# Layer 1 of a graph network: old message sums enter PSUM by an identity product instead of being added on VectorE

## The diff under test

Ahead of a block's four products TensorE no longer clears `ps_m`: it multiplies the identity with the sums so far (two fp32 products of 2 x 136 = 272 columns each), so that the window in PSUM starts from them. The four slots are added there as before, and ScalarE copies the finished window back to `message_sum` at the start of the next step. VectorE's add goes away, and with it the loads of base numbers on VectorE; TensorE and ScalarE load them instead. TensorE's identity product waits for the copy of the block before and, in the step in which a node tile is rescaled, for the rescaling.

```diff
+def carry_window(pe, m, ps, sums, base, width):
+    for half in range(U // 2):
+        pe.matmul(ps[:, 2 * half:2 * half + 2, 0:width], m.ident[:], sums[:, 2 * half:, :][:, bass.ds(base, 2), :],
+                  start=True, stop=False, skip_group_check=True)
...
         @block.scalar
...
+                if b == B - 1 and off + B > LAG + 1:
+                    first = max(w - 1, 0)
+                    count = min(w - 1 + B, NB) - first
+                    values = numbers(nc, act, m.base_i, first, count, g.NT - 1)
+                    bases.update({first + k: v for k, v in enumerate(values)})
+                if 0 <= w - 1 < NB:
+                    act.wait_ge(summed_m, w)
+                    act.copy(m.message_sum[:, bass.ds(bases[w - 1], U), :], ps_m[:, :, 0:W]).then_inc(kept, 1)
                 if off + 1 < NB:
                     copy_turned(j + 1, off + 1)
...
         @block.vector
...
-                if b == B - 1 and off + B > LAG + 1:
-                    first = max(w - 1, 0)
-                    count = min(w - 1 + B, NB) - first
-                    values = numbers(nc, dve, m.base_i, i * RING + first, count, g.NT - 1)
-                    bases.update({first + k: v for k, v in enumerate(values)})
...
-                if 0 <= w - 1 < NB:
-                    acc = m.message_sum[:, bass.ds(bases[w - 1], U), :]
-                    dve.wait_ge(summed_m, i * RING + w)
-                    dve.wait_ge(added, i * RING + w)
-                    dve.tensor_tensor(acc, acc, ps_m[:, :, 0:W], ALU.add).then_inc(added, 1)
...
                 if b == 3 and middle:
-                    dve.wait_ge(added, i * RING + w + 1)
+                    wait_before(dve, kept, w)
                     node = numbers(nc, dve, m.node_i, (grp - 1) * GS, 1, g.NT - 1)[0]
                     rescale_sums(n, grp, node)
...
         @block.tensor
...
                         numbers_of.update({("window", w + k): values[k * U:(k + 1) * U] for k in range(count)})
+                        values = numbers(nc, pe, m.base_i, w, count, g.NT - 1)
+                        numbers_of.update({("base", w + k): v for k, v in enumerate(values)})
...
                 if 0 <= w < NB:
-                    pe.wait_ge(added, i * RING + w + 1)
-                    clear_window(pe, m, ps_m, W)
+                    if w == 0:
+                        pe.wait_ge(sums_preset, 1)
+                    else:
+                        pe.wait_ge(kept, w)
+                    if b == 3 and middle:
+                        pe.wait_ge(rescaled, grp)
+                    carry_window(pe, m, ps_m, m.message_sum, numbers_of["base", w], W)
                     pe.wait_ge(column_ready, i * RING + w + 1)
                     pe.wait_ge(message_ready, i * RING + w + 1)
```

More of the change, by code:

```diff
@@ L1393, in attend @@
             sem("summed_c"), sem("z_ready"), sem("bent"), sem("weighed"), sem("scored"))
-        message_ready, column_ready, summed_m, added = (
-            sem("message_ready"), sem("column_ready"), sem("summed_m"), sem("added_m"))
+        message_ready, column_ready, summed_m, kept = (
+            sem("message_ready"), sem("column_ready"), sem("summed_m"), sem("sums_kept"))
+        sums_preset = sem("sums_preset")
         dst_copied, score_turned, rows_copied = sem("dst_copied"), sem("score_turned"), sem("rows_copied")
@@ L1443, in _ @@
         def _(act):
+            bases = {}
             def make_onehot(j, off):
@@ L1525, in _ @@
             dve.wait_ge(preset, 5)
-            dve.sem_inc(added, 1)
+            dve.sem_inc(sums_preset, 1)
             def find_runs(n, grp):
@@ L1601, in rescale_sums @@
                 dve.wait_ge(rescaled, grp)
-            bases = {}
             def one_step(i, off):
```

## The program it belongs to

```python
x = _layernorm(x + L0(x, edge_index, W, b))
# layer 1, self loops (mean edge attribute) included
s = leaky_relu(x_l[src_f] + x_r[dst_f] + e, 0.2)      # e = edge_attr @ W_e
alpha = einsum('ehc,hc->eh', s, att)
ex = exp(alpha - segment_max(alpha, dst_f)[dst_f])
alpha = ex / segment_sum(ex, dst_f)[dst_f]
msg = x_l[src_f] * alpha[:, :, None]
out = segment_sum(msg, dst_f) + bias
x = _layernorm(x + out)
```

## Where the time went without the edit

| what | value |
| --- | --- |
| time, median of 3 runs | 1379.99 us (1375.14 to 1381.72) |
| profiled execution, own time | 1374.87 us |
| its span | 1373.0 us |
| TensorE (PE) busy | 1069.8 us, 78% |
| VectorE (DVE) busy | 1088.3 us, 79% |
| ScalarE (ACT) busy | 818.5 us, 60% |
| GpSimd (POOL) busy | 911.3 us, 66% |
| VectorE's add of the window into `message_sum`, L1639, from 600 to 1330 us | 111 records, 79.0 us, 711 ns each |
| GpSimd's gathers of layer 1, L1435 | 429 records, 438.5 us, 1022 ns each |
| mean granted TensorE clock of the profiled execution | 0.909 of full speed |

### Its profile

The page is one execution under the profiler, slowest core; times in us unless marked ns, Lnnn a source line. Parts: engine busy times, 40 slices in busy tenths (PEclk is TensorE's granted clock), DMA queues, the critical chain, the costliest instruction groups (busy, mean ns, idle before and its releaser), DMA issues. The chain is left out here.

```text
span 1373.0 us, 29774 instructions
## 1 busy us (share of the span) xinstructions
PE 1069.8 (78%) x8076; PEld 955.3 (70%) x8076; DVE 1088.3 (79%) x2198; ACT 818.5 (60%) x2284; POOL 911.3 (66%) x898
## 2 busy tenths in 40 slices
PE   6576798698788688669978888888788888878760
PEld 4365697588678687557667777777678777777740
DVE  8887788888887566656468888888988898898866
ACT  4260497389379658504567666666666666666416
POOL 0677777777777777730276777777777777777304
PEclk9695699999989999899989999999998999999875
DMA  2111333334333444411223333333333333333001
GB/s 69 37 49 51 108 109 111 111 96 120 108 97 112 118 133 134 132 36 46 62 69 103 101 100 99 97 99 99 100 96 97 98 97 98 100 102 90 24 1 47
DMA packets 154724, 122.11 MB, mean 89 GB/s; under 512 B 19931, under 2 KB 139960, under 8 KB 154568
## 3 DMA queue, kind: packets, MB, share of 16 engines
q1 hardware_dynamic: 126888, 63.47, 16.2%
q0 software_dynamic: 27680, 56.74, 15.0%
HBM read 116.90 MB, written 3.24 MB: 88 GB/s over the span
## 5 line engine op out<-in xcount | busy, mean ns | idle before, releaser
L488 POOL DMA_INDIRECT gathered<-in_x,row_idx x416 | 431.0, 1036 | 156.7 <-issue 124.4
L1435 POOL DMA_INDIRECT xl<-xl_rows,src_idx x429 | 438.5, 1022 | 142.2 <-issue 128.3
L1713 PE MATMUL ps_cs<-w_e,attr_t 128*125 128x128 f32 x904 | 184.8, 288 | 0.0
L1714 PE MATMUL ps_cs<-src_sum,onehot_ct 128*125 x904 | 184.3, 288 | 0.0
L499 ACT ACTIVATE apart<-column,dst_lo 125x128 f32<-125x128 f32 x452 | 143.9, 389 | 21.7 <-DVE dst_lo L860 14.7
L1015 PE MATMUL ps_g<-gathered,onehot_s 128*128 x1040 | 154.6, 296 | 0.0
L1448 ACT ACTIVATE apart<-column,dst_lo 125x128 f32<-125x128 f32 x452 | 144.2, 395 | 5.4 <-PEq L1140 5.3
L1713 PEld LDWEIGHTS ps_cs<-w_e,attr_t 128*125 128x125 f32 x904 | 146.4, 203 | 0.0
L1714 PEld LDWEIGHTS ps_cs<-src_sum,onehot_ct 128*125 128x125 f32 x904 | 145.8, 203 | 0.0
L1015 PEld LDWEIGHTS ps_g<-gathered,onehot_s 128*128 128x128 f32 x1040 | 141.5, 210 | 5.0 <-issue 0.2
L738 DVE TENSOR_TENSOR src_sum<-src_sum,ps_g 128x516 f32 x130 | 89.5, 688 | 66.7 <-PE ps_g L1015 56.6
(11 more groups left out here) (325 smaller groups left out, 2286.8 us busy)
## 6 DMA issues: line engine op xcount, KB each, us to landing
attr<-in_ea SPq DMA_DIRECT2D x452, 62.5 KB
attr_c<-in_ea SPq DMA_DIRECT2D x452, 62.5 KB
xl<-xl_rows,src_idx POOLq DMA_INDIRECT x449, 3.2
gathered<-in_x,row_idx POOLq DMA_INDIRECT x416, 3.4
xl_rows<-x_nodes SPq DMA_DIRECT2D x5, 320.0 KB, 2.5
out<-x SPq DMA_DIRECT2D x4, 320.0 KB
out<-x SPq DMA_DIRECT2D x1, 256.0 KB
gathered<-in_src SPq DMA_DIRECT2D x1, 207.5 KB
```

Of the source, the lines that this page charges most:

```text
L488: pool.indirect_dma_start(out=rows[:, k % (RING_G * U), 0:P], out_offset=None, in_=a["x"], in_offset=bass.IndirectOffsetOnAxis(ap=row_idx[ ...
L1435: pool.indirect_dma_start(out=xl[off % RING][:, u, :], out_offset=None, in_=m.xl_rows, in_offset=bass.IndirectOffsetOnAxis(ap=m.src_idx[:, ...
L1713: pe.matmul(out, attr_t[off % 2][:, u, :], m.w_e[:], start=True, stop=False)
L1714: mm = pe.matmul(out, onehot_t[off % 2][:, u, :], m.src_sum[:, bass.ds(numbers_of["node", off][u], 1), 0:P], start=False, stop=True)
```

## On the chip

The kernel now needs 2.4% more time.

The changed kernel takes 1415.3 us (median of 5 runs, 1403.04 to 1419.31) against 1379.99 us; the ratio is 1.0235, 95% interval 1.0198 to 1.0271. It is slower by about 35 us, and the predicted 1419 us was 4 us off.

The account below looks back on a forecast made before the run. The prediction held GpSimd full in a near tie of three engines, with TensorE paying for the change: 41 us over 104 steps, plus 3 us of drain, less 5 us of clock, about +39 us, 1419 us, range 1398 to 1438.

Parts of the forecast that it names:

- Bound by three nearly tied engines: Layer 1, 5.36 us a step: GpSimd full, VectorE 89% busy, TensorE 83% busy and losing 26.3 of 300 us to number loads.
- VectorE's relief: Layer 1 steps: dropping the add takes 0.71 us a step off VectorE, which by itself can bring almost nothing.
- ScalarE's copy is free: ScalarE's new copy, estimated at 0.62 us, fits in the 1.2 us a step that ScalarE idles.
- The size of the columns: TensorE's two identity products, 544 fp32 columns, take about 0.95 us instead of the clear's 0.25: 0.70 us a step more.
- their price in time: TensorE's extra work beyond its free room lengthens each step: 0.39 us over 104 steps, 41 us, shrinking waits included.
- 0.27 us of room: TensorE's free room in each layer 1 step before the change, beside the 5.09 us it was said to need.
- the 5.09 us that TensorE was said to need a step: TensorE's need per layer 1 step before the change, without its wait for VectorE's add (15.0 us in 300).
- The added numbers at 0.06 us a step: TensorE's number loads: a ninth to an eighth more numbers add some 0.06 us a step.
- The waits that shrink inside the softmax seam: TensorE's waits there shrink as VectorE arrives sooner, so 5.85 us a step is taken as 5.75.
- A better clock, -5 us: A granted clock somewhat better than this window's 0.95 takes some 5 us off the total.
- The drain: Nine drain steps, a serial chain of identity product, four products and copy, add about 3 us.

## Afterwards

### Why the prediction came out near the time, and which step of it failed

**The main cause.** The change makes TensorE the slowest engine of layer 1, and it does so by two things together: 0.68 us a step of fp32 identity columns, and a third register load of 0.78 us on TensorE's queue, twice per group of six steps. TensorE needed 34.0 us for a group, which took 32.1 us before and for which GpSimd's gathers need about 31.7 us (24 of 1.02 us, each with 0.30 us of issue; an estimate from these rows). With the load alone moved to a place where TensorE has products queued, all columns kept, the kernel took 1370.7 us instead of 1415.3 us, 0.6% less than before the change. With only half of the columns and the load left in place it took 1384.9 us. Either one nearly pays for the loss, since TensorE's time counts only above what the gathers need; so 35 us can't be split into a share of each. The added loads without the added columns were not measured.

**Bound by three nearly tied engines: right.** GpSimd was said to be full, and VectorE's relief to bring almost nothing by itself. With zero products, no base loads on TensorE and no add on VectorE the kernel took 1367.9 us, 1.1% less than before; with a quarter of the gathers left out as well it took 1338.4 us, and VectorE's waits for gathered rows (40.7 us in 300) were gone. In the kernel before, GpSimd was 345.1 us busy and 100.9 us issuing in 450 us.

**ScalarE's copy is free: right.** It was estimated at 0.62 us and took 0.61 us. The kernel of 1367.9 us above has it and its handshake.

**The size of the columns: right, their price in time: not shown as forecast.** 0.70 us a step was forecast and the timeline shows 0.68. The prediction charged them in full beyond 0.27 us of room, which made 41 us over the steps. The columns put alone into the kernel before cost 21 us (1403.1 us, at a granted clock of 1.00 instead of 0.95), and in the changed kernel with the load moved they cost nothing against the kernel before. The step that failed is the 5.09 us that TensorE was said to need a step: it counted the idle time at number loads, 26.3 us in 300, as fixed need. The loads stand at two places in a group of six steps, so there are two gaps. A good part of the second was only exposed because TensorE had too little queued: with the longer products it shrank from about 1.13 to 0.70 us, and with the load moved it vanished. TensorE then carried all columns in 5.2 us a step, at the granted clock of 1.00.

**The added numbers at 0.06 us a step: the term that was mis-sized.** It was scaled by the count of numbers, an eighth more of them. But a load of three numbers took 0.78 us and one of twelve 0.85: the price does not go by the count. Against the kernel with the load moved the two gaps of a group are 2.43 + 0.70 us instead of 1.59 + 0, which is 1.54 us a group or 0.26 us a step, four times the forecast. Net against the kernel before the gaps grew only from 1.59 + 1.13 to 2.43 + 0.70 us, 0.07 us a step, since the longer products hide more. That is why the error does not show in the sum.

**The waits that shrink inside the softmax seam: right in kind, too small.** The prediction took 0.10 us a step off for them. Before the change TensorE waited for the run ends and for the shifted scores:

```profile
PE ps_rows L1747 <- DVE run L1537: 6.2, 9, 0.7
...
PE ps_back L1751 <- ACT shifted L1502: 2.9, 8, 0.5
```

Both rows are gone after the change, 9.1 us in 56 steps or 0.16 us a step. With these terms TensorE's sum is 5.09 + 0.68 + 0.07 - 0.16 = 5.68 us a step, close to the 5.67 us of a group of 34.0 us; the forecast was 5.75 us. Before the change a step took 5.35 us (32.1 us a group), so 104 steps cost some 33 us where 41 us were forecast.

**A better clock, -5 us: missed.** It stayed at 0.95. Behind nearly every long gap pairs of products ran at the lower level, mostly seven or eight of them, 0.43 us apart instead of 0.22, about 1.7 us a group. The one group between 800 and 1250 us that kept the higher clock took 32.4 us instead of 34.0 us. With the load moved the clock was 1.00 in all steps. So of the 2.6 us a group that the moved load brought about 1.6 us are the clock, and the other 1.0 us is what the shorter gaps brought; this comes from one group of one trace, not from a run of its own. Against the kernel before the clock is only a small part of the loss, as it fell there too behind some gaps of 1.6 us. What decides it is open: with the same loads and the same 2.4 us gap, but VectorE's add in place, the clock stayed at 1.00.

**The drain: right.** From the last score to the last window of sums in SBUF the profiled executions took 29.0 us before and 31.6 us after, 2.6 us more where 3 were forecast. The rest of the longer span arose in the steps: first to last score 587.9 us before and 615.1 us after.

So the engine was the right one, and that the time came out within 4 us is in part luck: the columns were charged in full on top of idle time that can hide, the load far too low, the shrinking waits too low, and the clock gain did not come; these errors nearly cancel. The Trainium skill, "Perfetto Trace Analysis", section "Identifying the Most-Contended Engine", has one optimise the engine of the highest occupancy and warns that the busy share of matmuls measures TensorE's headroom poorly. The trace agrees: TensorE's matmuls were busy 83% before the change, below VectorE's 89%, and yet it became the slowest engine; 26.3 us in 300 of its idle time stood at number loads.

### What to carry to other kernels

When work moves to another engine, price the register loads that its dynamic addresses need by what one such load takes in the trace, not by its count of numbers, and look where they stand: here they were exposed in full behind a wait, and cost nothing where the engine still had products queued. Idle time of an engine before a change is not its fixed need; see whether it would hide under a longer queue before adding the new work on top. And when several engines are nearly tied, undo each part of a change alone before giving it up: here one moved load turned 2.4% slower into 0.6% faster.

### What the runs showed of the hardware

Register loads from SBUF on TensorE's queue took 0.85 us for twelve numbers, 0.78 us for three and 1.48 us for six base numbers, while VectorE's load of one number took 0.30 us; the duration does not follow the count. TensorE's granted clock in the steps was 0.95 in the kernel before and after the change, and 1.00 in three variants with fp32 products of full width, one of them with gaps of 2.4 us. So the same gap of 2.4 us stood ahead of a drop in one kernel and of none in another, and what else decides it is open.
